# A fourth PSUM bank for the transposed scores, shared with the fillers, and all eight score matmuls of a step ahead of the weighing of the values

## The chip, the cores and the metric

The kernel runs on one core of a Trainium2 chip, in one launch. The metric is the device time of that core in microseconds. The engines are named as the profile names them: PE (matmuls; PEld is its loading of weights), DVE, ACT, POOL and SP, which issues nearly all DMAs.

## What is computed

One layer of a transformer with adaptive normalisation, on `x` of 4 batches x 1024 tokens x 256 features: an attention of 16 heads of 16 features each, then a recurrent cell over the four batches in place of a feed-forward net. Cut to what matters:

```python
mod = (silu(c) @ wmod).reshape(4, 6, 1, 256)              # shifts, scales, gates per batch
h = layernorm(x) * (1 + ca) + sa
Q, K, V = heads(h @ Wq.T + bq), heads(h @ Wk.T + bk), heads(h @ Wv.T + bv)
probs = softmax(Q @ K.T / sqrt(16))                        # 1024 x 1024 for each head
probs = probs * where(arange(1024) == 0, 0.5, 1.0)         # the first key counts half
x = x + ga * (merge(probs @ V) @ Wo.T + bo)
h = layernorm(x) * (1 + cb) + sb
c = c0                                                     # then, over the steps t of the first axis of h:
    f, i = sigmoid(h[t] @ wf.T + c @ uf.T + bf), sigmoid(h[t] @ wi.T + c @ ui.T + bi)
    g = tanh(h[t] @ wc.T + c @ uc.T + bc)
    c = f * c + i * g
x = x + gb * tanh(h @ wo.T + c_final @ uo.T + bo)
```

The kernel takes the four batches as the steps of the recurrence, and the 1024 tokens as its batch.

## The kernel before

**Steps.** Attention of a batch runs over 8 pairs of heads and, in each, over 8 tiles of 128 keys: 64 steps (`STEPS`), numbered i, four such phases one behind the other (batch 0 `first`, batches 1 and 2 `mid`, batch 3 `last`), a prologue ahead (`before`) and a tail behind (`after`). In each step PE computes the following.

- E, four matmuls (`exponents`, L425): transposed scores of 128 keys by 512 queries into the PSUM banks `scoresT`, for the two heads and the two halves of the queries. The row maxima are part of the operands already. ACT takes the exponential of each into `probs` (L638).
- M, four matmuls (`max_scores`, L411): the scores of 128 queries by 512 keys of a pair of heads 13 steps ahead (`LEAD`), into the banks `scores`. DVE takes the row maximum of each (`maximum`, L747). The last 13 steps of batch 3 have no M.
- W (`weigh_values`, L444): values times the `probs` of the step before, four matmuls into four strips of 32 partitions of the bank `acc`. In the profile each is two records, so W has eight.
- F, a filler in most steps (`fill`): one piece of the projections, transposes and gates of the batch before, of the normalisation of the batch after, or of the softmax's own: `norm` (in steps with i % 8 == 2) and `maxT` (i % 8 == 4). Long fillers are `qk`, `v`, `wo`, `pre` and `gate`; short ones are the transposes `oT`, `hT`, `h2T` and `norm`.

E and M have contractions of 51 and 48 rows. The two heads lie in partitions 0 to 63 and 64 to 127, so two neighbours in the order use different halves of the rows.

**Order.** There is no scheduler: each engine has its own hand-written program, and semaphores tie them. On PE a step reads E0 E1, M0 M1, W, E2 E3, M2 M3, F (`steps`, L572 to L589). ACT takes the four exponentials of a step, then reads the filler if it is one of ACT's (`BY_ACT`). DVE takes the four maxima, then reads the filler if it is one of its own (`norm`, `v`, `wo`, `pre`), then does work on normalisations and gates (`steps`, L931 to L968).

**Banks.** Of eight PSUM banks three are `scoresT` and three `scores`, each a ring: the n-th matmul of its kind waits for the reading of the one three before (`freed`, L194). One is `acc`, one `aux`. Every filler of a step goes into `aux` and waits until the filler before it is read (`fill`, L484 to L496); in the last 13 steps every other one goes to `scores[0]`. Prologue and tail use all seven other than `acc` in turn (`turns`).

**The start of the cell.** `from_c0` (L536) multiplies the first state with the three recurrent matrices, 24 matmuls of one column (L544), in step 61 of batch 0, from the split weights `w_hi` and `w_lo`; DVE adds the biases.

Of the kernel before, what the change touches and what calls it, by code (L numbers as in the profile page):

```python
# [18 lines left out]
F32 = mybir.dt.float32  # L19
# [17 lines left out]
BANKS = 3  # L37
RING = 4
# [33 lines left out]
FIRST_CELL = 61  # L72
# [21 lines left out]
class Phase:  # L94
# [8 lines left out]
    def __init__(self, b, base, split_base, qkv, post, plan=None):  # L103
        self.b, self.base, self.split_base, self.qkv, self.post = b, base, split_base, qkv, post
        self.by_turns = plan is not None
        self.plan = self.of_steps() if plan is None else plan
        self.order, n = {}, [0, 0]
        for _, name, k in self.plan:
            self.order[name, k] = tuple(n)
            n[name in BY_ACT] += 1  # L110
        self.size = tuple(n)
        self.places = [self.place(n) for n in range(len(self.plan))] if self.by_turns else []

        late = [(name, k) for i, name, k in self.plan if i is not None and not maxima_run(self, i)]
        self.beside = late[1::2]
        self.late = late
        self.features = [(name, k) for _, name, k in self.plan if name in FEATURES]
        self.at = {step: (name, k) for step, name, k in self.plan}

    def of_steps(self):  # L120
# [7 lines left out]
        if not self.post:  # L128
            plan.append((FIRST_CELL, "from_c0", 0))
# [13 lines left out]
    def place_before(self, n):  # L143

        same = [m for m in range(n) if self.places[m] == self.places[n]]
        return self.plan[same[-1]][1:] if same else None

# [15 lines left out]
def planned(*parts):  # L163
# [4 lines left out]
                   ("mod_rows", range(4)), ("qk", range(4, 8)), ("maxT", [GROUPS - 1]))  # L168
# [43 lines left out]
def adaln_layer(nc, x, w_all, cols_in, rows_in, cT, wmod_in, pieces, x1_spill, pre_spill, out):  # L212
    ctx = ExitStack()
    with ctx:
# [163 lines left out]
        def bank(ph, name, k):  # L378

            if (name, k) in ph.beside:  # L380
                return scores[0]
            return turns[ph.places[sum(ph.order[name, k])]] if ph.by_turns else aux
# [14 lines left out]
        def _(pe):  # L397
# [15 lines left out]

            def exponents(ph, i, n):
# [3 lines left out]
                m = 4 * i + n  # L418
# [5 lines left out]
                wait_past(pe, exp_done, freed(m, 4 * STEPS * ph.b + m))  # L424
                mm(scoresT[m % BANKS][:, :], k_of(slot, h)[0:ROWS, kt * P:(kt + 1) * P],  # L425
# [58 lines left out]
            def fill(ph, name, k):  # L484
                n = [(a, c) for _, a, c in ph.plan].index((name, k))
                back = 2 if (name, k) in ph.late[1:] else 1
                if ph.by_turns and ph.place_before(n):
                    wait_read(ph, *ph.place_before(n))
                elif (name, k) in ph.beside[:1]:
                    pe.wait_ge(scores_used, 4 * STEPS * BATCH)  # L490
                elif not ph.by_turns and n >= back:

                    wait_read(ph, *ph.plan[n - back][1:])
                elif n == 0:
                    wait_past(pe, act_read, ph.base[1])
                    wait_past(pe, dve_read, ph.base[0])  # L496
# [39 lines left out]
                elif name == "from_c0":  # L536
                    pe.wait_ge(w_split, 4)
                    pe.wait_ge(columns_in, 16)
                    for gate in range(GATES):
                        for et in range(DT):  # L540
                            col = gate * DT + et
                            for n in range(2 * DT):
                                w, dt = (w_hi, w_lo)[n // DT], n % DT
                                one = mm(dst[:, col:col + 1],  # L544
                                         w.bitcast(F32)[:, UF + gate, dt, et * P:(et + 1) * P],
                                         cols[:, C0, dt:dt + 1], start=(n == 0), stop=(n == 2 * DT - 1))
# [81 lines left out]
        def _(act):  # L628
            run = nc.scalar.activation

            def exponentials(ph, i):
# [3 lines left out]
                for n, (h, qh) in enumerate(T_ORDER):  # L635
                    m = 4 * i + n
                    act.wait_ge(scoresT_full, 4 * STEPS * ph.b + m + 1)
                    run(probs[:, i % 2, h, qh * HALF:(qh + 1) * HALF], scoresT[m % BANKS],  # L638
# [6 lines left out]
            def evacuate(ph, name, k):  # L645
# [37 lines left out]
                elif name == "gate":  # L683
# [7 lines left out]
                    if ph.b == 1:  # L691

                        if k == 0:
                            act.wait_ge(dve_read, first.read("from_c0", 0))
# [43 lines left out]
        def _(dve):  # L738
# [100 lines left out]
            def evacuate(ph, name, k):  # L839
# [4 lines left out]
                if name == "from_c0":  # L844
                    for gate in range(GATES):
                        one = v.scalar_tensor_tensor(first_bias[:, gate, :], src[:, gate * DT:(gate + 1) * DT],
                                                     1.0 if gate == 2 else 0.5, cols[:, BF + gate, :], ALU.mult, ALU.add)
                    one.then_inc(dve_read, 1)
# [173 lines left out]
            for i in range(STEPS - LEAD, STEPS):  # L1022
# [5 lines left out]
                for n in range(4):  # L1028
                    maximum(before, i, n)
                if (hp, kt) == (GROUPS + 1, 0):  # L1030
# [33 lines left out]
        def _(pool):  # L1064
# [114 lines left out]
            def steps(ph):  # L1179
                for i in range(STEPS):  # L1180
# [250 lines left out]
```

## Time and profile before

| | |
|---|---|
| runs shown | 1118.82 and 1136.98 us, median 1127.9 us |
| the profiled execution's own time | 1129.26 us |
| its span | 1127.4 us |
| PE, PEld | 1052.4 us (93%), 520.1 us (46%) |
| DVE | 863.4 us (77%) |
| ACT | 658.3 us (58%) |
| POOL | 286.6 us (25%) |
| mean granted TensorE clock | 0.938 of full speed |

A row of the timeline has the start and length in microseconds, the engine, the line of the kernel, the operation, output and inputs with their sizes, and how many instructions it merges; in brackets, how long the engine was idle before it and who ended that. PE's matmuls are pipelined, so the lengths of neighbours overlap; the distance from one start to the next is what counts. The granted clock is 1.00 at 2.4 GHz and 0.50 at 1.2 GHz.

### The profile page before, as it was taken

How to read it: one execution, taken by the hardware profiler on the slowest of the kernel's cores; microseconds unless marked ns; L12 is line 12 of the kernel's file. 1: busy time of each engine (PE TensorE's matmuls, PEld its weight loads, DVE VectorE, ACT ScalarE, POOL GpSimd, SP SyncE). 2: the span in 40 equal slices, each digit the busy share in tenths (PEclk: the TensorE clock that was granted, in tenths of full speed). 3: DMA queues.
4: the chain of work that ended last, by engine and by line, in shares of the span. 5: the costliest groups of instructions: out<-in, count | busy, mean ns of one | idle time of the engine just before them, and what ended most of it. 6: DMA issues, size and time to landing. Idle time of an engine off the chain costs nothing.

```text
span 1127.4 us, 16390 instructions
## 1 busy us (share of the span) xinstructions
PE 1052.4 (93%) x5864; PEld 520.1 (46%) x5864; DVE 863.4 (77%) x1652; ACT 658.3 (58%) x1227; POOL 286.6 (25%) x283
## 2 busy tenths in 40 slices
PE   5899999999999999999999999999999999998792
PEld 4643344433534444444344454555343334554681
DVE  6586977888599889888799887686778997612657
ACT  3114776677475767767567767555666776565131
POOL 4200144970122441100333412000320011103225
PEclk9955999999699999999799999999989999998896
DMA  7850124122210341221512321011212110005006
GB/s 256 182 120 3 42 78 124 36 71 40 87 31 23 104 134 38 54 63 44 108 30 67 134 74 55 25 48 35 72 29 67 31 29 2 19 21 188 19 1 205
DMA packets 58145, 78.55 MB, mean 70 GB/s; under 512 B 20816, under 2 KB 39120, under 8 KB 57040
## 3 DMA queue, kind: packets, MB, share of 16 engines
q1 hardware_dynamic: 57872, 77.11, 23.9%
q8 instruction: 47, 0.77, 0.3%
q10 hardware_dynamic: 192, 0.39, 0.2%
q14 instruction: 34, 0.28, 0.1%
HBM read 44.97 MB, written 27.26 MB: 64 GB/s over the span
## 4 chain that ended last, share of the span: by engine, by line
PE 71%; DVE 16%; issue 7%; POOL 2%; DMA 2%; ACT 2%; POOLq 0%; ACTq 0%; SPq 0%; DVEq 0%
PE acc L444 19%; PE scoresT L425 17%; PE scores L411 13%; DVE max_half L747 8%; PE aux L458 4%; PE aux L460 3%; PE aux L459 3%; PE aux L468 2%; PE aux L477 2%; PE aux L470 1%; PE aux L469 1%; ACT probs L638 1%; PE aux L544 1%; PE aux L501 1%; DVE max_parts L769 1%
## 5 line engine op out<-in xcount | busy, mean ns | idle before, releaser
L747 DVE TENSOR_REDUCE max_half<-scores 128x1 f32<-128x512 f32 x1024 | 643.5, 683 | 155.3 <-PE scores L411 154.7
L638 ACT ACTIVATE probs<-scoresT 128x512 f32<-128x512 f32 x1024 | 551.3, 598 | 250.3 <-PE scoresT L425 250.3
L411 PE MATMUL scores<-stack 48*128 48x512 f32 x1024 | 299.6, 449 | 19.2 <-DVE max_half L747 16.7
L425 PE MATMUL scoresT<-stack 51*128 51x512 f32 x1024 | 293.6, 509 | 7.9 <-ACT probs L638 7.5
L444 PE MATMUL acc<-probs,v_now 128*32 128x512 f32 x2048 | 288.5, 636 | 2.3 <-ACT probs L638 1.2
L425 PEld LDWEIGHTS scoresT<-stack 51*128 51x128 f32 x1024 | 114.3, 190 | 306.9 <-ACT probs L638 241.5
L411 PEld LDWEIGHTS scores<-stack 48*128 48x128 f32 x1024 | 148.7, 197 | 79.8 <-DVE max_half L747 72.0
L444 PEld LDWEIGHTS acc<-probs,v_now 128*32 128x32 f32 x2048 | 41.5, 110 | 81.3 <-issue 71.3
L1082 POOL TENSOR_SCALAR f_hi<-whole 128x512 fp32r<-128x512 f32 x36 | 22.3, 621 | 183.7 <-ACT whole L668 121.0
L1176 POOL TENSOR_SCALAR cell<-cell_sum 128x1024 f32<-128x1024 f32 x8 | 8.4, 1048 | 201.0 <-DVE cell_sum L837 201.0
L458 PE MATMUL aux<-f_hi,w_hi 128*128 128x512 f32 x122 | 54.1, 444 | 1.3 <-POOL cell_lo L1102 1.3
L460 PE MATMUL aux<-f_hi,w_lo 128*128 128x512 f32 x122 | 48.1, 394 | 0.0
L459 PE MATMUL aux<-f_lo,w_hi 128*128 128x512 f32 x122 | 47.8, 392 | 0.0
L696 ACT ACTIVATE gates<-aux,cols 128x512 f32<-128x512 f32 x23 | 15.8, 689 | 53.7 <-PE aux L460 53.7
L1084 POOL TENSOR_TENSOR f_lo<-whole,f_hi 128x512 fp32r<-128x512 f32 x36 | 46.2, 1282 | 3.0
L1073 POOL TENSOR_SCALAR parts<-whole 128x512 fp32r<-128x512 f32 x28 | 17.4, 621 | 110.7 <-ACT whole L677 103.5
L468 PE MATMUL aux<-w_hi,f_hi 128*128 128x256 f32 x148 | 45.0, 304 | 0.0
L1148 POOL TENSOR_TENSOR rstd<-var_eps,minus_half 128x4 f32<-128x4 f32 x16 | 16.4, 1023 | 107.6 <-DVE var_eps L786 107.2
L469 PE MATMUL aux<-w_lo,f_hi 128*128 128x256 f32 x148 | 41.2, 279 | 0.0
L470 PE MATMUL aux<-w_hi,f_lo 128*128 128x256 f32 x148 | 41.1, 278 | 0.0
L835 DVE SCALAR_TENSOR_TENSOR gates<-gates 128x512 f32<-128x512 f32 x16 | 12.3, 768 | 35.2 <-ACT gates L696 35.2
L1075 POOL TENSOR_TENSOR parts<-whole,parts 128x512 fp32r<-128x512 f32 x28 | 35.9, 1283 | 2.3
(203 smaller groups left out, 1065.2 us busy)
## 6 DMA issues: line engine op xcount, KB each, us to landing
stack<-halves SPq DMA_DIRECT2D x378, 64.0 KB, 2.9
halves<-parts SPq DMA_DIRECT2D x32, 512.0 KB, 2.9
x<-in_x SPq DMA_DIRECT2D x4, 1024.0 KB, 6.9
xn<-in_x SPq DMA_DIRECT2D x3, 1024.0 KB, 5.9
x_spill<-x SPq DMA_DIRECT2D x3, 1024.0 KB, 4.6
pre_spill<-attn SPq DMA_DIRECT2D x12, 256.0 KB, 2.0
stack<-pre_spill SPq DMA_DIRECT2D x3, 1024.0 KB, 6.9
probs<-x_spill SPq DMA_DIRECT2D x12, 256.0 KB, 6.0
```

Source lines behind the costliest of these rows:

```text
L411: mm(scores[m % BANKS][:, :], q_of(slot, h)[0:STACK, kt * P:(kt + 1) * P], k_of(slot, h)[0:STACK, kh * HALF:(kh + 1) * HALF], start=True, ...
L425: mm(scoresT[m % BANKS][:, :], k_of(slot, h)[0:ROWS, kt * P:(kt + 1) * P], q_of(slot, h)[0:ROWS, qh * HALF:(qh + 1) * HALF], start=True, s ...
L444: one = mm(acc[j:j + 32, :], v_now[:, kt, head * VW:head * VW + 32], probs[:, (i - 1) % 2, h, qh * HALF:(qh + 1) * HALF], start=(kt == 0), ...
L458: mm(dst, w1, hi[:, dt, :], start=begin, stop=False)
L459: mm(dst, w1, lo[:, dt, :], start=False, stop=False)
L460: one = mm(dst, w2, hi[:, dt, :], start=False, stop=end)
L468: mm(by_token(dst)[:, c, :], f_hi[:, dt, t], w_hi[:, u, dt, :], start=(dt == 0), stop=False)
L469: mm(by_token(dst)[:, c, :], f_hi[:, dt, t], w_lo[:, u, dt, :], start=False, stop=False)
L470: one = mm(by_token(dst)[:, c, :], f_lo[:, dt, t], w_hi[:, u, dt, :], start=False, stop=(dt == DT - 1))
L638: run(probs[:, i % 2, h, qh * HALF:(qh + 1) * HALF], scoresT[m % BANKS], ACT.Exp).then_inc(exp_done, 1)
L747: v.tensor_reduce(max_half[:, hp % 2, col:col + 1], scores[m % BANKS][:, :], AX.X, ALU.max).then_inc(scores_used, 1)
L1084: g.tensor_tensor(f_lo[:, dt, half], whole[:, k % 2, :], f_hi[:, dt, half].bitcast(F32), ALU.subtract).then_inc(split_features, 1)
```

## The change

The bank `aux` becomes a fourth bank of the ring `scoresT`. In a phase the four E of a step and its filler take turns in that ring of four (`turn_of_banks`, `take_turn`): each waits for the reading of what stood in its bank before, an exponential or a filler. In the last 13 steps of batch 3, which have no M, the fillers go round the three banks `scores`. M keeps its ring of three.

On PE a step now reads E0 E1, M0 M1, E2 E3, M2 M3, W, F.

`from_c0` leaves step 61 of batch 0. It is now three fillers of the prologue, one for each gate, among the 13 steps that hold M alone, and multiplies with the weights as they came from memory (`raw[2]`, in the buffer of `cell`), so 12 matmuls instead of 24. POOL waits for the last of them before it splits those weights.

The diff, without lines that only pass on a name:

```diff
+TURNS = 4
@@ class Phase
+    def turn_of_banks(self):
+        if self.by_turns:
+            return []
+        at = {i: (name, k) for i, name, k in self.plan}
+        ring = []
+        for i in range(STEPS):
+            ring += [4 * i + n for n in range(4)]
+            if i in at and at[i] not in self.late:
+                ring.append(at[i])
+        return ring
+
+    def turn(self, user):
+        n = self.ring.index(user)
+        return (n - len(self.ring)) % TURNS, self.ring[n - TURNS] if n >= TURNS else None
@@ PROLOGUE
-                   ("mod_rows", range(4)), ("qk", range(4, 8)), ("maxT", [GROUPS - 1]))
+                   ("mod_rows", range(4)), ("qk", range(4, 8)), ("from_c0", range(GATES)), ("maxT", [GROUPS - 1]))
@@ PSUM
-        scoresT = [pb(f"scoresT{i}", [P, HALF]) for i in range(BANKS)]
+        scoresT = [pb(f"scoresT{i}", [P, HALF]) for i in range(TURNS)]
         scores = [pb(f"scores{i}", [P, HALF]) for i in range(BANKS)]
-        aux = pb("aux", [P, HALF])
-        turns = [aux] + scores + scoresT
+        turns = scoresT[3:] + scores + scoresT[:3]
@@ PE
+            def take_turn(ph, user):
+                place, prior = ph.turn(user)
+                if prior is None:
+                    wait_past(pe, exp_done, 4 * STEPS * ph.b - TURNS + place + 1)
+                elif isinstance(prior, int):
+                    wait_past(pe, exp_done, 4 * STEPS * ph.b + prior + 1)
+                else:
+                    wait_read(ph, *prior)
+                return scoresT[place]
@@ fill
-                elif not ph.by_turns and n >= back:
-                    wait_read(ph, *ph.plan[n - back][1:])
+                elif not ph.by_turns:
+                    take_turn(ph, (name, k))
@@ from_c0
-                    pe.wait_ge(w_split, 4)
+                    pe.wait_ge(rest_in, 48)
+                    lo, hi, src = raw[2]
+                    u = src.rearrange("p (u t d) -> p u t d", u=hi - lo, t=DT)
+                    for et in range(DT):
+                        for dt in range(DT):
+                            one = mm(dst[:, et:et + 1], u[:, UF - lo + k, dt, et * P:(et + 1) * P], cols[:, C0, dt:dt + 1],
+                                     start=(dt == 0), stop=(dt == DT - 1))
@@ steps
                 for i in range(STEPS):
-                    for n in (0, 1):
-                        exponents(ph, i, n)
-                    if maxima_run(ph, i):
-                        for n in (0, 1):
-                            max_scores(ph, i, n)
+                    for half in range(2):
+                        for n in (2 * half, 2 * half + 1):
+                            exponents(ph, i, n)
+                        if maxima_run(ph, i):
+                            for n in (2 * half, 2 * half + 1):
+                                max_scores(ph, i, n)
                     if prior or i:
                         weigh_values(ph, i)
-                    for n in (2, 3):
-                        exponents(ph, i, n)
-                    if maxima_run(ph, i):
-                        for n in (2, 3):
-                            max_scores(ph, i, n)
                     if i in ph.at:
                         fill(ph, *ph.at[i])
@@ POOL
                         split_weights(1)
+                        pool.wait_ge(full, before.full("from_c0", GATES - 1))
                         split_weights(2)
```

PE's order in a step of batch 0 that has the filler `norm`, before the change; `scoresT` rows are E, `scores` rows M, `acc` rows W, and the number behind a name is its bank:

```order
L425 MATMUL scoresT0<-stack 128x512 [waits exp_done]
L425 MATMUL scoresT1<-stack 128x512 [waits exp_done]
L411 MATMUL scores0<-stack 128x512 [waits scores_used]
L411 MATMUL scores1<-stack 128x512 [waits scores_used]
L444 MATMUL acc<-probs,v_now 32x512 [waits exp_done]
L444 MATMUL acc<-probs,v_now 32x512 x3
L425 MATMUL scoresT2<-stack 128x512 [waits exp_done]
L425 MATMUL scoresT0<-stack 128x512 [waits exp_done]
L411 MATMUL scores2<-stack 128x512 [waits scores_used]
L411 MATMUL scores0<-stack 128x512 [waits scores_used]
L501 MATMUL aux<-ident,o_raw 128x128 [waits acc_used,act_read]
L501 MATMUL aux<-ident,o_raw 128x128 x3
```

The same step on PE after the change:

```order
L451 MATMUL scoresT2<-stack 128x512 [waits exp_done]
L451 MATMUL scoresT3<-stack 128x512 [waits exp_done]
L428 MATMUL scores0<-stack 128x512 [waits scores_used]
L428 MATMUL scores1<-stack 128x512 [waits scores_used]
L451 MATMUL scoresT0<-stack 128x512 [waits exp_done]
L451 MATMUL scoresT1<-stack 128x512 [waits exp_done]
L428 MATMUL scores2<-stack 128x512 [waits scores_used]
L428 MATMUL scores0<-stack 128x512 [waits scores_used]
L470 MATMUL acc<-probs,v_now 32x512 [waits exp_done]
L470 MATMUL acc<-probs,v_now 32x512 x3
L530 MATMUL scoresT2<-ident,o_raw 128x128 [waits acc_used,exp_done]
L530 MATMUL scoresT2<-ident,o_raw 128x128 x3
```

The six rows of E and M that stood on both sides of W stand ahead of it now, and the filler has a bank of the ring and waits for an exponential in place of the filler before it. The fourth M of the step still takes the bank of the first (`scores0`).

In the prologue, on PE among the steps that hold M alone, after the change (before it there were M rows only):

```order
L428 MATMUL scores0<-stack 128x512 [waits scores_used]
L428 MATMUL scores1<-stack 128x512 [waits scores_used]
L572 MATMUL scoresT2<-cols,cell 128x1 [waits columns_in,rest_in,act_read]
L572 MATMUL scoresT2<-cols,cell 128x1 x3
L428 MATMUL scores2<-stack 128x512 [waits scores_used]
L428 MATMUL scores0<-stack 128x512 [waits scores_used]
L428 MATMUL scores1<-stack 128x512 [waits scores_used]
L428 MATMUL scores2<-stack 128x512 [waits scores_used]
L572 MATMUL scoresT3<-cols,cell 128x1 [waits columns_in,rest_in,act_read]
L572 MATMUL scoresT3<-cols,cell 128x1 x3
```

Three such groups of four stand there, one behind each of three steps of four M.

## Rows read from the trace of the kernel before

**Rows 1.** Timeline, PE, a step of batch 1 with a long filler.
```profile
400.17 0.50 PE L425 MATMUL scoresT<-stack 51*128 51x512 f32 x2
...
400.82 1.07 PE L444 MATMUL acc<-probs,v_now 128*32 128x512 f32 x8
401.82 0.50 PE L425 MATMUL scoresT<-stack 51*128 51x512 f32 x2
...
402.48 0.50 PE L458 MATMUL aux<-f_hi,w_hi 128*128 128x512 f32 x1
...
404.06 0.50 PE L425 MATMUL scoresT<-stack 51*128 51x512 f32 x2
```

**Rows 2.** Timeline, PE, PEld and DVE, batch 0 around a step without a filler.
```profile
218.96 0.50 PE L425 MATMUL scoresT<-stack 51*128 51x512 f32 x2
...
219.53 0.40 PE L425 MATMUL scoresT<-stack 51*128 51x512 f32 x1
219.73 2.48 DVE L747 TENSOR_REDUCE max_half<-scores 128x1 f32<-128x512 f32 x4 [0.46 <-PE scores L411]
...
220.13 0.49 PE L425 MATMUL scoresT<-stack 51*128 51x512 f32 x1 [0.21 <-ACT probs L638]
...
220.47 0.18 PEld L411 LDWEIGHTS scores<-stack 48*128 48x128 f32 x1 [0.15 <-DVE max_half L747]
...
220.90 1.07 PE L444 MATMUL acc<-probs,v_now 128*32 128x512 f32 x8
```

**Rows 3.** Timeline, PE, starts of other fillers and of the E behind each.
```profile
406.37 0.66 PE L501 MATMUL aux<-ident,o_raw 128*128 128x128 f32 x4
...
406.96 0.50 PE L425 MATMUL scoresT<-stack 51*128 51x512 f32 x2
...
413.53 0.24 PE L504 MATMUL aux<-ident_bf,max_parts 128*48 128x128 bf16 x1
...
413.70 0.84 PE L425 MATMUL scoresT<-stack 51*128 51x512 f32 x2
...
694.11 0.51 PE L458 MATMUL aux<-f_hi,w_hi 128*128 128x512 f32 x1
...
697.08 0.50 PE L425 MATMUL scoresT<-stack 51*128 51x512 f32 x2
```

**Rows 4.** Timeline, PE: E0 of steps 10 (batch 0), 0, 0, 0 and 51 (batch 3).
```profile
119.54 0.40 PE L425 MATMUL scoresT<-stack 51*128 51x512 f32 x1
...
308.02 0.80 PE L425 MATMUL scoresT<-stack 51*128 51x512 f32 x2 [0.84 <-ACT probs L638]
...
542.80 0.49 PE L425 MATMUL scoresT<-stack 51*128 51x512 f32 x2 [0.17 <-ACT probs L638]
...
798.11 0.49 PE L425 MATMUL scoresT<-stack 51*128 51x512 f32 x2 [0.17 <-ACT probs L638]
...
982.51 0.50 PE L425 MATMUL scoresT<-stack 51*128 51x512 f32 x2
```

**Rows 5.** Timeline, DVE, batch 1: reading of the filler wo0, first maxima behind it.
```profile
339.76 0.69 DVE L883 TENSOR_TENSOR attn<-aux,mod_rows 128x512 f32<-128x512 f32 x1 [0.41 <-PE aux L470]
...
341.76 2.47 DVE L747 TENSOR_REDUCE max_half<-scores 128x1 f32<-128x512 f32 x4
```

**Rows 6.** Chain that ended last: start, us, what; the piece of `from_c0`.
```profile
289.56 8.87 PE aux L544 x48
```

**Rows 7.** Windows: stretch, length; each engine's busy us; then granted clock, DMA share, GB/s.
```profile
119.00:289.00 170.00, 165.46 (x984) 70.12 (x983) 146.34 (x284) 121.20 (x233) 76.61 (x88) 1.00 0.22 60
...
544.50:557.50 13.00, 13.00 (x50) 4.54 (x48) 6.80 (x11) 5.60 (x11) 6.52 (x5) 0.50 0.63 87
817.00:828.00 11.00, 11.00 (x48) 4.07 (x49) 5.86 (x11) 5.73 (x11) 2.02 (x3) 0.54 0.01 2
```

**Rows 8.** Timeline, PE, start of batch 0: E2 of two steps without a filler.
```profile
83.36 0.79 PE L425 MATMUL scoresT<-stack 51*128 51x512 f32 x2
...
87.95 0.80 PE L425 MATMUL scoresT<-stack 51*128 51x512 f32 x2
```

More of the change, by code:

```diff
@@ L114, in __init__ @@
         late = [(name, k) for i, name, k in self.plan if i is not None and not maxima_run(self, i)]
-        self.beside = late[1::2]
         self.late = late
+        self.ring = self.turn_of_banks()
         self.features = [(name, k) for _, name, k in self.plan if name in FEATURES]
@@ L127, in of_steps @@
                 plan.append((i, name, k))
-        if not self.post:
-            plan.append((FIRST_CELL, "from_c0", 0))
         for hp in range(GROUPS):
@@ L146, in place_before @@
         return self.plan[same[-1]][1:] if same else None
+    def turn_of_banks(self):
[7 more added lines that the diff above has]
+                ring.append(at[i])
+        assert all(isinstance(user, int) for user in ring[-TURNS:])
+        return ring
+    def turn(self, user):
+        n = self.ring.index(user)
+        return (n - len(self.ring)) % TURNS, self.ring[n - TURNS] if n >= TURNS else None
     def full(self, name, k):
@@ L378, in bank @@
         def bank(ph, name, k):
-            if (name, k) in ph.beside:
-                return scores[0]
-            return turns[ph.places[sum(ph.order[name, k])]] if ph.by_turns else aux
+            if ph.by_turns:
+                return turns[ph.places[sum(ph.order[name, k])]]
+            if (name, k) in ph.late:
+                return scores[ph.late.index((name, k)) % BANKS]
+            return scoresT[ph.turn((name, k))[0]]
         def qk_before(ph, name):
@@ L485, in fill @@
                 n = [(a, c) for _, a, c in ph.plan].index((name, k))
-                back = 2 if (name, k) in ph.late[1:] else 1
-                if ph.by_turns and ph.place_before(n):
+                if (name, k) in ph.late:
+                    turn = ph.late.index((name, k))
+                    if turn < BANKS:
+                        pe.wait_ge(scores_used, 4 * STEPS * BATCH)
+                    else:
+                        wait_read(ph, *ph.late[turn - BANKS])
+                elif not ph.by_turns:
+                    take_turn(ph, (name, k))
+                elif ph.place_before(n):
                     wait_read(ph, *ph.place_before(n))
-                elif (name, k) in ph.beside[:1]:
-                    pe.wait_ge(scores_used, 4 * STEPS * BATCH)
-                elif not ph.by_turns and n >= back:
-                    wait_read(ph, *ph.plan[n - back][1:])
                 elif n == 0:
@@ L536, in fill @@
                 elif name == "from_c0":
-                    pe.wait_ge(w_split, 4)
+                    pe.wait_ge(rest_in, 48)
                     pe.wait_ge(columns_in, 16)
[L539 to L546, printed above, removed]
+                    lo, hi, src = raw[2]
[4 more added lines that the diff above has]
+                                     start=(dt == 0), stop=(dt == DT - 1))
                 elif name == "pre":
@@ L637, in exponentials @@
                     act.wait_ge(scoresT_full, 4 * STEPS * ph.b + m + 1)
-                    run(probs[:, i % 2, h, qh * HALF:(qh + 1) * HALF], scoresT[m % BANKS],
+                    run(probs[:, i % 2, h, qh * HALF:(qh + 1) * HALF], scoresT[ph.turn(m)[0]],
                         ACT.Exp).then_inc(exp_done, 1)
@@ L693, in evacuate @@
                         if k == 0:
-                            act.wait_ge(dve_read, first.read("from_c0", 0))
+                            act.wait_ge(dve_read, before.read("from_c0", GATES - 1))
                         bias = first_bias[:, gate, et:et + 1]
@@ L844, in evacuate @@
                 if name == "from_c0":
[L845 to L848, printed above, removed]
+                    v.scalar_tensor_tensor(first_bias[:, k, :], src[:, 0:DT], 1.0 if k == 2 else 0.5, cols[:, BF + k, :],
+                                           ALU.mult, ALU.add).then_inc(dve_read, 1)
                 if name == "norm":
@@ L1029, in _ @@
                     maximum(before, i, n)
+                _, name, k = before.plan[BESIDE_SCORES + min(i - (STEPS - LEAD), 7)]
+                if name == "from_c0":
+                    evacuate(before, name, k)
                 if (hp, kt) == (GROUPS + 1, 0):
```

5 lines of the change are left out of this document (1 added, 4 removed).

## Prediction

> **What bounds the kernel now.** I read the profile in this order: the page's first part, the timeline of one step with a filler and of one without, the granted clock by stretch, and the starts of the batches. PE is by far the busiest engine, with DVE next (the table above), so closing PE's gaps can save little, and a new gap on PE costs its full length unless something else was late already.
>
> Call the four matmuls of L425 in a step E0 to E3, those of L411 M0 to M3, the weighing of the values (L444) W, and the filler F. A step with a long F (six matmuls of 512 columns) is now two bursts of four with W between them [rows 1]: E0 at 400.17, W at 400.82, E2 at 401.82, F at 402.48, the next E0 at 404.06. That is 0.65 + 1.00 + 0.66 + 1.58 = 3.89 us with no wait in it: the maxima of M0 and M1 are taken during W, those of M2 and M3 during F. A step without F lacks that second cover [rows 2]: E2, E3, M2, M3 and the next step's E0, E1, M0, M1 stand in one row of eight. It begins at 218.96 and W starts at 220.90, so the eight take 1.94 us, not 2 x 0.66. Two waits are in there: the eight's fourth E (220.13) waits for ACT, because E has three banks, and its fourth M (its weights load at 220.47) waits for DVE, because M has three banks too. DVE had been idle 0.46 us and started 0.77 us after the row of eight began, one maximum takes 2.48 / 4 = 0.62 us, and M's weights are loaded right behind it; 0.43 us later W starts. So the last of the two waits to end is DVE's.
>
> **What the change does, part by part.** *The order.* All eight now stand together in every step, and W and F come behind [rows 1, 2]. Wherever a step has an F, two covered bursts become one row of eight whose fourth M needs the bank of M0 of the same step. The sibling bank that the change adds is E's; M keeps three. The wait for ACT goes; the wait for DVE, the later of the two, stays. Therefore I price each row of eight at the 1.94 us of rows 2. Lower bound: no wait at all, about 0.57 + 0.66 = 1.23 us (an undisturbed four is 0.66 in rows 1; in rows 2 the next E follows 0.57 us behind the first, at 219.53). Upper bound: 1.94 plus whatever makes DVE late, priced below. I take 1.94, because DVE was already idle when that row's first M landed, so a longer rest for DVE cannot start it sooner.
>
> W to the next E is 1.00 us [rows 1]; W to F has no row, and I give it the same 1.00. A step after the change is then 1.94 + 1.00 = 2.94 us plus F. From [rows 3], F is 0.59 us for a transpose or norm (406.37 to 406.96), 0.17 for maxT (413.53 to 413.70), and 2.97 for a gate that also has the cell's operands (694.11 to 697.08); a long F is 1.58 [rows 1]. So: long 4.52, gate with cell 5.91, short 3.53, maxT 3.11, none 2.94.
>
> Counting fillers in the plan and comparing with the starts of the batches [rows 4]: Batch 0, steps 10 to 63 (the ten before run at the low clock with hardly any filler; I leave them as they are), has 12 long, 11 short, 7 maxT, 24 none: 54.2 + 38.8 + 21.8 + 70.6 = 185.4 us; now 308.02 - 119.54 = 188.5. That is -3.1, the removal of `from_c0` from step 61 included. Batch 1 has 32 long, 20 short, 8 maxT, 4 none, 251.9 us; now 234.8: +17.1. Batch 2 has 20 long, 12 gates with cell, 20 short, 8 maxT, 4 none, 268.6; now 255.3: +13.2. Batch 3 to step 50 has 6 long, 6 gates with cell, 15 short, 6 maxT, 18 none, 187.1; now 184.4: +2.7.
>
> Sum +30. The gain is in it as well: what F waits for the single `aux` bank today, and every other stall of the present steps, is part of "now" and not of the new sum. The last 13 steps have no M; I leave them and the tail unchanged.
>
> *DVE late.* The work that DVE does between a step's M3 and the next M0 has slack in the new order only until 0.77 us into the next step, since F ends with the step. The reading of a filler by DVE (0.69 us) just fits; what follows it in the same step does not. Today in batch 1 DVE reads wo0 at 339.76, as soon as PE has filled it and thus as the next step begins, does the moments, and takes that step's first maximum at 341.76 [rows 5]: 2.0 us later and not 0.77, so some 1.3 us late. In the new order all of that lengthens the row of eight. I count for a full batch: two such steps (wo0, wo1) 2.7; wo3, v0 and v1 with a normalisation behind them 2.4; the sum of gates behind pre0 1.4; three more sums or products of gates behind short steps 2.6; eight norms at 0.3, 2.4. That is 11.5, twice 23; 2.5 in batch 0 and 4.5 in batch 3. Sum +30; between 0 (made up in long steps) and 45.
>
> *The ring.* E3 now waits for the filler of the step before to be read, and behind it on PE stand M2, M3 and W. The reading ends some 0.7 to 0.8 us into the step (0.69 us long, rows 5), and M3 waits until about 1.5 us anyway, so this costs nothing while DVE is on time; where DVE is late it is the same lateness, counted above.
>
> *`from_c0`.* It leaves step 61, where its 48 matmul records took 8.87 us [rows 6]. It comes back as 24, cut in three, among M-only steps of the prologue. Bounds: 0 (PE waits for DVE there) and 24/48 x 8.87 = 4.4 us; I take +2, as each piece delays the next M and DVE has at most three banks of lead. The weights that it now reads are among SP's first transfers. On DVE it adds three tiny operations, on POOL a wait at step 36 for something done long before.
>
> *The clock.* It stands at 1.00 from 119 to 289, with a row of eight and its waits in most steps, and at 0.50 from 544.5 to 557.5, where a batch begins [rows 7]. The new pauses are those of the first stretch, so I keep the high level, and allow two low stretches at the starts of batches: about 2.5 steps each, 1.65 us a step (from 83.36 to 87.95 at the low level, 4.59 us [rows 8], against 2.94). +8.
>
> Sum: 30 + 30 + 8 + 2 = +70 us on the profiled execution's 1129.3: **1199 us**. Against the median of the runs shown, 1127.9, the profiled execution is 0.1% high; the two runs lie 1118.8 to 1137.0, so the base itself is known to about 9 us.
>
> **The rivals.** *A, faster: the wait for DVE does not appear*, so that eight take 1.23 us. The 154 long, gate and short steps save 0.71 us each (109 us); the 79 others only 0.37, since four maxima take 2.48 us and a step can't be under some 2.57 (29 us): 1199 - 138 = 1061 us. For it speaks that PE leaves the small-row shape of E and M twice in a step with F today (for W and for F) and only once afterwards. The Trainium skill, "TensorEngine Tiling (Array Packing)", section Key Properties, says that changing the tiling mode drains TensorE; in the rows a four costs 0.66 with a change behind it and about 0.57 without. Against it: M0's maximum cannot end before 0.77 + 0.62 = 1.39 us, whatever PE does, and M3 stands in order ahead of W. It decides where the row of eight would last over 1.39 us by itself. Chance 0.07.
>
> *B, no change that can be told:* the wait is half covered (eight in about 1.6 us: 154 x 0.34 = 52 us less) and DVE's lateness is partly made up. 1199 - 52 - 10 = 1137 us. No row shows such cover. Chance 0.06.
>
> *C, slower still: the clock falls in more places.* In batch 3 it fell in the middle of the fillers too (0.54 over 817 to 828 [rows 7]), behind steps in which PE waited long. The late-DVE steps make such waits at some ten places; at 5 us each, 1199 + 50 = 1249 us. The Trainium skill, "TensorE: Matmul & The Clock Gate", section "A second HAM failure mode: psum-queue depth-cycling", reports a kernel whose clock swings because PE pauses briefly in every iteration for its banks, which is what each new row of eight does. By that rule much of the kernel would be at the low level; here the trace disagrees for 170 us, the stretch 119 to 289 at 1.00. Chance 0.17.
>
> **How the numbers follow.** Forecast 0.70, A 0.07, B 0.06, C 0.17. The forecast's own range is 1161 (30 + 2, no lateness, no dips) to 1230 (lateness at its upper bound, two dips more). Left out at the bottom are A and B; the range from 1155 to 1245 takes in about half of C. A measurement of this kernel can tell about 2%, 23 us, from no change: faster 0.07, same 0.06, slower 0.87.
>
> **What would show it.** In the changed kernel's timeline a step with a long F should be 4.5 us: W 1.94 us behind E0, with M3's weights waiting for DVE `max_half` about 0.77 + 0.62 us behind E0; PE's wait for that releaser should grow by roughly 100 us in the list of waits. The waits of E for ACT should be gone. Batch 1 should take 260 to 270 us, not 235. No long stretch of tiny matmuls should stand at the end of batch 0. I am wrong if W stands less than 1.5 us behind E0 in filler steps, if PE's order on the chip lets W or F go ahead of the waiting M3, or if the clock falls through most of a batch.

## The result, and the profile after

| | before | after |
|---|---|---|
| median of the runs | 1129.88 us (10 runs, 1112.49 to 1136.98) | **1206.73 us** (11 runs, 1199.51 to 1215.43) |
| ratio | | **1.077**, 95% interval 1.071 to 1.084 |
| the profiled execution | 1129.26 us | 1206.83 us |
| its mean granted clock | 0.938 | 0.949 |

The kernel became 7.7% slower; 1199 us was forecast, inside 1155 to 1245. The ratio takes only those runs of the kernel before that lie within 1.5% of its fastest, so it is above the 1.068 of the two medians. The loss is 77 us between the medians, 78 between the profiled executions and 86 by the ratio, where 70 was forecast. In the changed kernel E stands in L451, M in L428, W in L470, the maximum in L770 and the exponential in L661.

The first part of the page after the change (busy microseconds, share of the span, instructions), and the granted clock in 40 slices:

```profile
PE 1099.3 (91%) x5840; PEld 555.2 (46%) x5840; DVE 854.0 (71%) x1652; ACT 645.5 (54%) x1227; POOL 286.7 (24%) x283
...
PEclk9959999999968999999989999999898999999796
```

PE's share of the longer span fell from 93 to 91%, DVE's from 77 to 71%. PE's busy time itself grew by 47 us, though it has no more matmuls than before: two that run side by side are counted once (a pair of E takes 0.50 us, at 412.92 below), while M2 and M3, 0.39 us for the two at 402.16 in the kernel before, now start one behind the other (0.82 us, at 414.11). So part of the wait lies inside PE's busy time. The list of waits (engine and line, releaser: microseconds in total, times, longest) for PE and its weight loads, first of the kernel before, then of the changed one, in each case PE's and then PEld's:

```profile
PE scores L411 <- DVE max_half L747: 16.7, 32, 1.1
...
PEld scoresT L425 <- ACT probs L638: 241.5, 353, 0.8
PEld scores L411 <- DVE max_half L747: 72.0, 176, 1.5
```

```profile
PE scores L428 <- DVE max_half L770: 56.0, 115, 1.5
...
PEld scores L428 <- DVE max_half L770: 166.9, 277, 1.9
...
PEld scoresT L451 <- ACT probs L661: 42.2, 55, 0.8
```

E's wait for ACT fell from 241.5 to 42.2 us, and M's wait for DVE grew from 88.7 to 222.9 (PE and PEld together). The weights of the fillers now wait for ACT too (43.6 us in L484), but that is hidden under W: the filler below starts 1.00 us behind W, just as E2 does in [rows 1]. Where M's wait lies in a step shows in the timeline of PE, PEld and DVE over a step of batch 1 with a long filler (it answers to [rows 1]):

```profile
412.92 0.50 PE L451 MATMUL scoresT<-stack 51*128 51x512 f32 x2
...
414.11 0.82 PE L428 MATMUL scores<-stack 48*128 48x512 f32 x2
414.86 1.07 PE L470 MATMUL acc<-probs,v_now 128*32 128x512 f32 x8
415.86 0.50 PE L484 MATMUL scoresT<-f_hi,w_hi 128*128 128x512 f32 x1
...
417.44 0.50 PE L451 MATMUL scoresT<-stack 51*128 51x512 f32 x2
...
413.69 2.48 DVE L770 TENSOR_REDUCE max_half<-scores 128x1 f32<-128x512 f32 x4 [1.55 <-PE scores L428]
...
413.76 0.18 PEld L451 LDWEIGHTS scoresT<-stack 51*128 51x128 f32 x1 [0.32 <-ACT whole L700]
...
414.43 0.18 PEld L428 LDWEIGHTS scores<-stack 48*128 48x128 f32 x1 [0.37 <-DVE max_half L770]
```

E0 at 412.92, W at 414.86: the row of eight takes 1.94 us, then 1.00 for W and 1.58 for the filler, 4.52 in all, where [rows 1] have 3.89. DVE starts 0.77 us behind E0, its first maximum of 0.62 us ends at 414.31, and M3's weights are loaded at 414.43. E3's weights (413.76) wait for the filler of the step before to be read by ACT, but M3, two places further on, waits longer.

The starts of E0 answer to [rows 4]: step 0 of batch 0, step 10, step 0 of batches 1, 2 and 3, step 51 of batch 3 (timeline, PE).

```profile
80.22 0.79 PE L451 MATMUL scoresT<-stack 51*128 51x512 f32 x1
...
113.22 0.50 PE L451 MATMUL scoresT<-stack 51*128 51x512 f32 x2
...
300.88 0.50 PE L451 MATMUL scoresT<-stack 51*128 51x512 f32 x2
...
577.16 0.50 PE L451 MATMUL scoresT<-stack 51*128 51x512 f32 x2
...
862.18 0.79 PE L451 MATMUL scoresT<-stack 51*128 51x512 f32 x2
...
1060.31 0.50 PE L451 MATMUL scoresT<-stack 51*128 51x512 f32 x2
```

And the windows (stretch, length; busy of PE, PEld, DVE, ACT, POOL; granted clock, DMA share, GB/s), which answer to [rows 7]:

```profile
90.00:332.00 242.00, 226.58 (x1311) 97.89 (x1309) 198.66 (x392) 162.56 (x318) 89.54 (x100) 1.00 0.23 61
332.00:367.00 35.00, 31.28 (x130) 15.79 (x128) 20.52 (x44) 10.63 (x22) 5.88 (x5) 0.66 0.02 5
...
861.00:868.00 7.00, 7.00 (x30) 2.68 (x23) 3.57 (x6) 2.99 (x6) 6.92 (x6) 0.52 0.42 96
```

For 242 us, with a row of eight and its wait in every step, the clock stays at its high level, 2.4 GHz. It falls where DVE is late: steps 9 to 14 of batch 1 (332.3 to 372.8) last 7.44, 6.46, 7.02, 5.66, 7.45 and 6.43 us. How that begins is seen on DVE, POOL and PE at step 9 (timeline):

```profile
332.44 0.69 DVE L904 TENSOR_TENSOR attn<-scoresT,mod_rows 128x512 f32<-128x512 f32 x1 [1.37 <-PE scoresT L496]
...
333.21 1.27 POOL L1187 TENSOR_TENSOR x<-attn,x 128x512 f32<-128x512 f32 x1 [2.63 <-DVE attn L904]
333.45 1.06 DVE L809 TENSOR_SCALAR var_eps<-mean_var 128x4 f32<-128x4 f32 x1
334.43 2.47 DVE L770 TENSOR_REDUCE max_half<-scores 128x1 f32<-128x512 f32 x4
...
335.16 0.50 PE L428 MATMUL scores<-stack 48*128 48x512 f32 x1 [1.24 <-DVE max_half L770]
335.59 1.94 PE L470 MATMUL acc<-probs,v_now 128*32 128x512 f32 x8
```

DVE reads wo0 at 332.44 and does the moments of a normalisation, so its first maximum starts at 334.43, 2.09 us behind E0 (332.34) in place of 0.77; in [rows 5] it was 2.00 us. PE stands for 1.24 us, and W behind it takes 1.94 us in place of 1.07: the low level. The low stretch at 861 (batch 3 begins at 862.18) stands behind such a wait as well, of 1.10 us at 860.34, in the last step of batch 2.

### The profile page after: what moved, and what is told of

The parts are those of the page before. It is cut to its first block, busy times and chain, and to the rows that moved or that the text cites. A ratio compares the mean times of both kernels' runs of the same rounds, so it can differ in the third digit from the quotient of the medians.

```text
span 1205.0 us, 16344 instructions
## 1 busy us (share of the span) xinstructions
PE 1099.3 (91%) x5840; PEld 555.2 (46%) x5840; DVE 854.0 (71%) x1652; ACT 645.5 (54%) x1227; POOL 286.7 (24%) x283
## 4 chain that ended last, share of the span: by engine, by line
PE 72%; DVE 22%; issue 3%; DMA 2%; POOL 1%; ACT 1%; POOLq 0%; ACTq 0%; SPq 0%; DVEq 0%
PE acc L470 19%; PE scores L428 15%; PE scoresT L451 13%; DVE max_half L770 13%; PE scoresT L484 4%; PE scoresT L486 3%; PE scoresT L485 3%; PE scoresT L494 2%; PE scoresT L503 2%; PE scoresT L530 2%; PE scoresT L495 2%; PE scoresT L496 2%; DVE xn L815 1%; PE scores L484 1%; PE scores L486 1%
## 5 line engine op out<-in xcount | busy, mean ns | idle before, releaser
L770 DVE TENSOR_REDUCE max_half<-scores 128x1 f32<-128x512 f32 x1024 | 635.0, 682 | 186.7 <-PE scores L428 186.5
L661 ACT ACTIVATE probs<-scoresT 128x512 f32<-128x512 f32 x1024 | 527.6, 604 | 209.5 <-PE scoresT L451 209.4
L428 PE MATMUL scores<-stack 48*128 48x512 f32 x1024 | 333.9, 439 | 57.9 <-DVE max_half L770 56.0
L451 PE MATMUL scoresT<-stack 51*128 51x512 f32 x1024 | 297.7, 469 | 0.8 <-DVE v_next L894 0.6
L470 PE MATMUL acc<-probs,v_now 128*32 128x512 f32 x2048 | 284.6, 629 | 0.5 <-ACT probs L661 0.5
L428 PEld LDWEIGHTS scores<-stack 48*128 48x128 f32 x1024 | 149.8, 193 | 172.7 <-DVE max_half L770 166.9
L451 PEld LDWEIGHTS scoresT<-stack 51*128 51x128 f32 x1024 | 129.0, 188 | 159.2 <-issue 46.1
L470 PEld LDWEIGHTS acc<-probs,v_now 128*32 128x32 f32 x2048 | 40.9, 109 | 66.4 <-ACT probs L661 46.4
L484 PE MATMUL scoresT<-f_hi,w_hi 128*128 128x512 f32 x138 | 61.8, 448 | 6.6 <-issue 3.3
L494 PE MATMUL scoresT<-w_hi,f_hi 128*128 128x256 f32 x164 | 53.4, 326 | 3.5 <-DVE f_lo L836 3.5
L486 PE MATMUL scoresT<-f_hi,w_lo 128*128 128x512 f32 x138 | 54.9, 398 | 0.0
L485 PE MATMUL scoresT<-f_lo,w_hi 128*128 128x512 f32 x138 | 54.7, 396 | 0.0
L484 PEld LDWEIGHTS scoresT<-f_hi,w_hi 128*128 128x128 f32 x138 | 26.2, 190 | 57.6 <-ACT probs L661 43.6
L494 PEld LDWEIGHTS scoresT<-w_hi,f_hi 128*128 128x128 f32 x164 | 34.5, 210 | 37.4 <-ACT probs L661 20.1
L495 PE MATMUL scoresT<-w_lo,f_hi 128*128 128x256 f32 x164 | 49.1, 299 | 0.0
L496 PE MATMUL scoresT<-w_hi,f_lo 128*128 128x256 f32 x164 | 48.7, 297 | 0.0
```

The lines of the kernel that those rows point to most:

```text
L428: mm(scores[m % BANKS][:, :], q_of(slot, h)[0:STACK, kt * P:(kt + 1) * P], k_of(slot, h)[0:STACK, kh * HALF:(kh + 1) * HALF], start=True, ...
L451: mm(take_turn(ph, 4 * i + n)[:, :], k_of(slot, h)[0:ROWS, kt * P:(kt + 1) * P], q_of(slot, h)[0:ROWS, qh * HALF:(qh + 1) * HALF], start=T ...
L470: one = mm(acc[j:j + 32, :], v_now[:, kt, head * VW:head * VW + 32], probs[:, (i - 1) % 2, h, qh * HALF:(qh + 1) * HALF], start=(kt == 0), ...
L484: mm(dst, w1, hi[:, dt, :], start=begin, stop=False)
L485: mm(dst, w1, lo[:, dt, :], start=False, stop=False)
L486: one = mm(dst, w2, hi[:, dt, :], start=False, stop=end)
```

## The experiments

The theory on trial: M3's wait for DVE, made by the order, is the whole loss; the fourth bank buys next to nothing, because it is not in the ring that waits; DVE's lateness adds to it, and the clock falls behind the longest of these waits. The rivals: the new ring itself costs time; the wait is another one (ACT, or PE's own length); or the clock falls for a reason of its own.

**1. Undo the order, keep the ring and the prologue's `from_c0`.**

```diff
 # steps on PE, after the change
-  E0 E1 M0 M1 E2 E3 M2 M3, W, F
+  E0 E1 M0 M1, W, E2 E3 M2 M3, F
```

> The changed kernel with one thing undone: W stands between the two halves of E and M again; the ring of four for E and fillers, and from_c0 in the prologue, stay. Theory (the loss is the order: the fourth M of a row of eight waits for DVE): fours of 0.66 us come back in steps with a filler, a long step is 3.9 us, and what is left are the small gains, so 1090 to 1115 us against 1130 of before. Rival (the loss is the ring: E waits for fillers to be read, and the order is harmless): stays near 1200 us.

Measured 1115.4 us, ratio 0.991 [0.987, 0.995], at the upper edge of what was expected. The whole loss is the order's: 1206.7 - 1115.4 = 91 us. And the ring brings no gain here. Starts of E0 from step to step in batch 1 agree with the kernel before in nearly every class, the first steps aside, where the clock fell differently (means of 4.38 us for `wo`, 4.15 for `qk`, 4.17 for `gate` in both kernels), so no filler had been waiting on `aux` at a cost.

**2. The order alone, and 3. `from_c0` alone**, each in the kernel before.

```diff
 # 2: steps on PE
-  E0 E1 M0 M1, W, E2 E3 M2 M3, F
+  E0 E1 M0 M1 E2 E3 M2 M3, W, F
 # 3: the prologue's fillers
-  ("qk", range(4, 8)), ("maxT", ...)
+  ("qk", range(4, 8)), ("from_c0", range(GATES)), ("maxT", ...)
```

> The kernel before with only the order changed (all eight of E and M, then W, then F); fillers keep the bank aux, E its three banks, from_c0 its place in step 61. Theory (order): W 1.94 us behind E0 in nearly all steps, total 1205 to 1235 us. Rival (ring): the wait for aux and the order cost nothing more, 1120 to 1145 us.

> The kernel before with only from_c0 moved into the prologue. Step 61 of batch 0 falls from 11.6 to some 2.9 us and the two steps behind it lose their low clock: -10 to -16 us, with +2 to +4 in the prologue, so 1113 to 1122 us. If the prologue's tiny matmuls let the clock come back later in batch 0, no gain.

Measured 1227.0 us, ratio 1.088 [1.081, 1.095], and 1113.8 us, ratio 0.988 [0.983, 0.992]. The order alone costs 98 us, `from_c0` alone brings 15. The waits of PE with the order alone:

```profile
PE scoresT L425 <- ACT probs L634: 82.3, 246, 0.6
PE scores L411 <- DVE max_half L743: 17.3, 28, 1.1
```

With three banks for E it is now E3 that waits, for ACT, and M3 behind it mostly finds its bank free (timeline, PE, a long step of batch 1 that begins at 412.19):

```profile
413.53 0.50 PE L425 MATMUL scoresT<-stack 51*128 51x512 f32 x1 [0.38 <-ACT probs L634]
```

In this kernel's timeline a long step is 4.59 us (412.19 to 416.78) with W 2.00 us behind E0, in place of 4.52 and 1.94. So the fourth bank does take the wait for ACT away, and under it lies DVE's, 0.06 us shorter; over some 230 steps that is 14 us. By the medians 1227.0 - 1206.7 = 20 us, less 15 for `from_c0`, leave 5; the runs of these kernels spread over 14 to 16 us, so the medians can't tell 5 from 14. In experiment 3 step 61 takes 2.61 us in place of 11.56, and the three steps behind it 9.4 in place of 13.6. In the old order the bank is worth nothing: 1113.8 us without it (experiment 3), 1115.4 with it (experiment 1).

**4. Halve the suspected wait:** in the changed kernel each maximum is taken over 256 of its 512 columns.

```diff
-  v.tensor_reduce(max_half..., scores[m % BANKS][:, :], AX.X,
+  v.tensor_reduce(max_half..., scores[m % BANKS][:, 0:HALF // 2], AX.X,
```

> The changed kernel, but each maximum on DVE reads only the first 256 of the 512 scores of its bank; the maxima over the other half of the keys are left out, PE's and ACT's work is the same. Theory (the fourth M waits for the first one's maximum on DVE): one maximum takes some 0.35 instead of 0.65 us, so W stands about 1.6 us behind E0 instead of 1.94, 0.3 us less in each of some 230 steps, and late-DVE steps shrink too: 1110 to 1140 us. Rival (eight small-row matmuls in a row cost 1.94 us by themselves): unchanged, 1195 to 1210 us.

Measured 1124.5 us, ratio 1.003 [0.998, 1.007]: 82 us came back, by DVE's work alone. The timeline of a long step of batch 1 (PE, then DVE):

```profile
364.93 0.50 PE L451 MATMUL scoresT<-stack 51*128 51x512 f32 x2
...
366.61 1.07 PE L470 MATMUL acc<-probs,v_now 128*32 128x512 f32 x8
...
369.20 0.50 PE L451 MATMUL scoresT<-stack 51*128 51x512 f32 x2
...
365.69 1.60 DVE L770 TENSOR_REDUCE max_half<-scores 128x1 f32<-128x256 f32 x4 [2.00 <-PE scores L428]
```

DVE starts 0.76 us behind E0 as before, and W stands 1.68 us behind E0 in place of 1.94. Steps without a filler have 1.67 too (2.67 us in all), so it is not a filler's reading that sets it: one maximum became 0.22 us shorter (1.60 / 4 = 0.40 in place of 0.62) and the row of eight 0.26.

**5. Hide the wait under W:** W ahead of the last two M.

```diff
-  E0 E1 M0 M1 E2 E3 M2 M3, W, F
+  E0 E1 M0 M1 E2 E3, W, M2 M3, F
```

> The changed kernel with W put one place earlier: E0 E1 M0 M1 E2 E3, W, M2 M3, F. Theory (the fourth M waits for the first one's maximum): W now covers that wait, so a long step is 3.9 to 4.0 us and the total 1095 to 1130 us. Rival (rows of many small-row matmuls cost by themselves, or the ring does): 1180 us or more.

Measured 1169.0 us, ratio 1.036 [1.031, 1.041]: a miss, some 40 us above the top of what was expected. The timeline of a long step shows why (ACT, PE and PEld):

```profile
394.73 0.50 PE L451 MATMUL scoresT<-stack 51*128 51x512 f32 x2
...
394.84 0.69 ACT L704 ACTIVATE whole<-scoresT,cols 128x512 f32<-128x512 f32 x1 [1.65 <-PE scoresT L486]
...
395.58 0.18 PEld L451 LDWEIGHTS scoresT<-stack 51*128 51x128 f32 x1 [0.32 <-ACT whole L704]
...
396.00 1.07 PE L470 MATMUL acc<-probs,v_now 128*32 128x512 f32 x8
...
399.01 0.50 PE L451 MATMUL scoresT<-stack 51*128 51x512 f32 x2
```

M3's wait is hidden, but E3 now waits for ACT to read the filler of the step before (until 394.84 + 0.69 = 395.53), which puts W 1.27 us behind E0. The two pairs of small-row matmuls with W between them take 1.27 + 1.00 + 0.42, and the step is 4.28 us, not 3.9. This is the price of the shared ring, invisible in the changed kernel because M3's wait lay over it.

**6. Give the extra bank to M instead**, with the new order: M has a ring of four, E and the fillers share three.

```diff
-BANKS = 3   # M
-TURNS = 4   # E and fillers
+BANKS = 4
+TURNS = 3
```

> The order of the changed kernel, but the fourth bank goes to M: M has a ring of four, E and the fillers share three. Theory: the wait for DVE goes and E3 now waits for the exponential of E0 of its own step, which ends 1.1 to 1.35 us behind E0, so W stands 1.7 to 1.95 us behind it: 1150 to 1205 us. Rival (the order costs whatever the banks): 1200 to 1210 us, with W at 1.94 and no wait for ACT in E3. If neither E nor M had to wait, 1.25 us and some 1070 us.

Two runs gave 1158.2 and 1176.3 us, within what was expected and 30 to 48 us below the changed kernel, but without an interval. Step lengths settle the question. A row of eight is still 1.90 to 2.00 us in about four of five steps (a long step 4.48 to 4.59), because E3 now waits for ACT, as in experiment 2 (list of waits, PEld, where M's wait for DVE no longer stands among the longest):

```profile
PEld scoresT L451 <- ACT probs L661: 141.7, 265, 1.0
```

But where DVE is late PE no longer waits for a maximum: step 9 of batch 1 has W at 1.91 us (342.30) behind E0 (340.39), with the maxima as late as ever, 2.10 us behind E0 (timeline, PE and DVE):

```profile
340.39 0.49 PE L451 MATMUL scoresT<-stack 51*128 51x512 f32 x2
...
341.51 1.06 DVE L809 TENSOR_SCALAR var_eps<-mean_var 128x4 f32<-128x4 f32 x1
...
342.30 1.07 PE L470 MATMUL acc<-probs,v_now 128*32 128x512 f32 x8
342.49 2.47 DVE L770 TENSOR_REDUCE max_half<-scores 128x1 f32<-128x512 f32 x4
```

So each of the two rings of three makes a row of eight last 1.9 us by itself; one bank more in either cannot free it. Four banks in both would make nine with `acc`, of eight that there are, so no run has that.

**7. Move DVE's late work:** the changed kernel with the moments of the next batch's normalisation two steps earlier (steps 6 and 7, behind transposes, not behind wo0 and wo1). **8.** The same in the kernel before, with `from_c0` moved as well.

```diff
-                    if ph.qkv and i in (8, 9):
-                        norm_moments(0, ph.b + 1, i - 8)
+                    if ph.qkv and i in (6, 7):
+                        norm_moments(0, ph.b + 1, i - 6)
```

> The changed kernel with the moments of the first normalisation taken two steps earlier on DVE and POOL (steps 6 and 7, whose fillers ACT reads, instead of 8 and 9, whose fillers DVE reads). Theory (late DVE lengthens the row of eight, and its long waits bring the low clock): steps 9 and 10 of batches 1 and 2 lose some 1.3 us each, and the low stretch at 332 to 367 goes, so 12 to 25 us less, 1182 to 1195 us. Rival (the low clock comes from elsewhere): 5 us less at most, 1200 to 1204 us, and the low stretch stays.

> The kernel before with from_c0 in the prologue and the moments two steps earlier: an attempt at a faster kernel. from_c0 alone gave 1114 us. Steps 8 to 12 of batches 1 and 2 wait some 1 to 2 us for DVE there: 2 to 5 us less, 1109 to 1112 us. If the moments only move the wait, 1114 us.

Measured 1203.4 us, ratio 1.071 [1.061, 1.082], and 1122.2 us, ratio 0.996 [0.990, 1.002]: by the totals the first hardly moved, as its rival said, and the second missed. In the steps of experiment 7 the mechanism shows all the same. The same steps as in the low stretch above, by the windows:

```profile
346.30:367.90 21.60, 20.03 (x122) 10.40 (x121) 17.32 (x33) 10.59 (x21) 3.84 (x3) 1.00 0.01 2
```

Where the changed kernel has 34.0 us at a clock of 0.65 (steps 9 to 13), these have 21.6 us at 1.00. Batch 1 shrank from 276.3 to 264.4 us. But batch 2 did not (285.3 against 285.0): its steps 9 and 10 shrank too (7.42 and 6.39 us to 4.51 and 3.52), but step 8 grew by 0.5, and its first three steps fell to the low clock (4.27, 4.59 and 5.60 us against 3.07, 2.94 and 3.52). And in this execution the clock fell early in the prologue, so E0 of batch 0 came at 89.4 us and not at 80.2. In experiment 8 the wait only moved: steps 9 and 10 of batch 1 shrank by 0.92 and 0.93 us against experiment 3, steps 7 and 8 grew by 1.57 and 1.40, where M's weights now wait (timeline, PEld, step 7):

```profile
333.86 0.18 PEld L408 LDWEIGHTS scores<-stack 48*128 48x128 f32 x1 [1.61 <-DVE max_half L742]
```

**9. The extra bank for M, and the old order.** Experiment 1's order with experiment 6's banks.

> Kernel before's order of a step (E0 E1 M0 M1, W, E2 E3 M2 M3, F), from_c0 in the prologue, and the extra bank given to M: M has a ring of four, E and the fillers share a ring of three. Compared with the kernel that has the same order and gives the bank to E and the fillers (1115.4 us). Theory (late DVE costs PE time through M's ring, also in the old order): the steps with a wait for a maximum behind a norm, wo or v filler get shorter by 0.3 to 1.2 us each, about 15 us in all, steps with a filler otherwise stay at 3.9 us, and the rows of eight without a filler stay near 1.9 us because E then waits for ACT: 1095 to 1105 us. Rival (PE makes DVE's lateness up in the covered steps, or E's shorter ring costs as much): 1110 to 1120 us.

Measured **1095.5 us**, ratio 0.979 [0.972, 0.986], the fastest of all. The ratio is against the kernel before and holds the gain of `from_c0` as well; against experiment 1 it is 0.979 / 0.991 = 0.988. M's waits for DVE fall away (PE and PEld, list of waits; experiment 1 has 28.0 and 101.5 us there), and E, in its ring of three with the fillers, now waits for DVE to read a filler (last line; experiment 1 has no such wait in its list).

```profile
PE scores L428 <- DVE max_half L774: 1.0, 2, 0.5
...
PEld scores L428 <- DVE max_half L774: 12.9, 39, 1.0
PEld scoresT L451 <- DVE o_tok L881: 26.1, 30, 1.3
```

Steps with a late DVE shrink as expected against experiment 1: wo1 4.83 to 3.92, pre1 4.78 to 3.92, gate3 5.23 to 4.41, v1 4.41 to 3.92. E's ring of three takes some of it back, h2T 3.10 to 3.35, maxT 2.49 to 2.85, and two steps in each middle batch much more, wo2 4.20 to 5.11 and hT2 3.40 to 4.25. From the start of batch 1 to the last E it is 707.9 us against 720.9 (998.60 - 290.75, 1013.63 - 292.77). So the spare bank was worth some 13 us in the ring whose reader runs late, and nothing in the other.

## Why the prediction was right, point by point

| stretch | predicted us | measured us |
|---|---|---|
| prologue | +2 | 80.22 - 76.22 = +4.0 |
| batch 0, steps 0 to 9 | 0 | 33.0 - 43.3 = -10.3 |
| batch 0, steps 10 to 63 | -3.1 + 2.5 | 187.7 - 188.5 = -0.8 |
| batch 1 | +17.1 + 11.5 | 276.3 - 234.8 = +41.5 |
| batch 2 | +13.2 + 11.5 | 285.0 - 255.3 = +29.7 |
| batch 3 to step 50 | +2.7 + 4.5 | 198.1 - 184.4 = +13.7 |
| clock, anywhere | +8 | in the rows above |
| last 13 steps; tail | 0 | -2.6; +2.4 |
| sum | +70 | +77.6 |

**The row of eight: right.** Where DVE is on time, long steps are 4.50 to 4.55, short 3.52, maxT 3.11, none 2.94, a gate with the cell 5.90, against 4.52, 3.53, 3.11, 2.94 and 5.91. The releaser, the distances (0.77 and 0.62 us) and the place were those of [rows 2], and experiment 4 shows the cause by halving the columns of a maximum. PE's and PEld's waits for the maximum grew by 39 + 95 us, where roughly 100 was forecast; E's waits for ACT should have gone, and 42 us of them stayed. The fit of 1.94 us is no accident: [rows 2] already held the very sequence that the change makes the rule.

**DVE late: right in size.** Measured as what W stands behind E0 beyond 1.94 us it is 2.5, 14.1, 12.2 and 7.2 us in the four batches. About 4 of that is the low clock's (W stands 2.72 us behind E0 in step 11 of batch 1 and 2.06 in the same step of batch 2, at the high clock), so some 32 for 30. The parts were less good. The norms were put at 0.3 each and cost about 0.1; the step behind wo2, which the count left out, cost 1.33.

**The clock: under-sized.** This is the term that failed. Two low stretches at the starts of batches, 8 us, were allowed; at the starts of batches 1 and 2 there is none to see (their first steps are 3.14, 2.94 and 3.07, 2.94 us), and the one at the start of batch 3 stands behind a late maximum. In the batches it fell behind DVE's late steps, which is where rival C put it. What the slow steps take from W to the next E beyond their nominal length adds up to 10.6 us in batch 1, 4.6 in batch 2 and 4.1 in batch 3, with the 4 above some 23 us for 8. This is why batch 1 took 276 us, above the 260 to 270 named as a sign. C's price of ten places by 5 us was too high: there are 14 such steps at some 1.7 us each. Experiment 7 speaks for the wait as the cause: with it gone from steps 9 to 11 the clock stays at 1.00 over steps 9 to 13. But that is one execution, and the link is not strict (last section).

**`from_c0`: right in kind, the prologue half-priced.** Step 61 shrank from 11.6 to 2.94 us. The pieces in the prologue (timeline, PE):

```profile
56.81 1.05 PE L572 MATMUL scoresT<-cols,cell 128*128 128x1 f32 x8
57.79 0.88 PE L428 MATMUL scores<-stack 48*128 48x512 f32 x3
...
59.75 1.86 PE L572 MATMUL scoresT<-cols,cell 128*128 128x1 f32 x8
```

The first runs at the high clock in 1.0 us to the next start, the other two at the low one in 1.8: 4.6 us for the three, just above the upper bound of 4.4, and 4.0 at the start of batch 0. They were not covered by PE's waits there, and experiment 3 shows the gain of the whole move, 15 us.

**The ring: right for this kernel, by cover only.** The wait of E3 for the filler was named and called hidden under M3's; it was. Experiment 5 shows the price when the cover goes.

**Luck.** The first ten steps were left as they are, but the clock came back at about 90 us and not 117, which gave 10 us. The change can't be credited with it: in the profiles here the clock falls between 42 and 60 us in the prologue of every kernel and comes back anywhere from 84 to about 140, in the new order (84 to 90 in three, later in three) as in the old. It paid for much of what the clock took elsewhere (23 us for 8): without it the sum would have been +88. In the working itself one bound does not come out: lateness at its upper bound and two dips more give 1199 + 15 + 8 = 1222, not 1230; the range that was named, 1155 to 1245, does not hang on it. The rivals: A falls with the releaser seen in every filler step; B with the steps' lengths; C happened in part.

## What to carry to other kernels

Before giving a spare bank to a ring, see which ring's wait ends last where PE stands, and with which reader's lateness; here, in the old order, M's ring with the late DVE gained some 1.2% from it and E's nothing. Before closing up matmuls of the same rings, price the longest row of them that results against the rings' depth, and look for that row in the profile of the present kernel; here the step without a filler had it. A wait priced at nothing because a longer one covers it comes due as soon as someone removes the longer one.

## What the runs showed of the hardware

**A tiny operation on DVE can last until POOL's neighbour ends.** L809 works on 4 elements a partition and takes 0.17 us as a median of its 16; beside POOL's L1187 (333.21 to 334.48) it takes 1.06 and ends with it at 334.51. The kernel before has this too (1.07 at 340.77), and so have experiments 6 and 8 (0.96 to 1.16). In experiment 7 it takes 0.17 at 338.33, where no operation of POOL runs as it starts, and 0.59 at 342.00, behind the start of one of POOL's of 0.62 at 341.95. A maximum beside a similar POOL operation is not longer: 2.48 us for four at 328.59, beside a POOL row of 1.28 us at 329.30. About 0.9 us of DVE's lateness in the wo steps is this. The Trainium skill, "SBUF — State Buffer", section "Who interferes with whom", says that DVE and GpSimd have one pair of ports in common under an exclusive lock, that a scalar operation on a tensor can need it and a reduction on trn2 can't; both rows agree.

**Short waits in every step left the clock high, single long ones mostly lowered it.** Over 90 to 332 us, with 0.4 us of wait in each step, it is 1.00. In the steps from 300 to 1060 us M waits over 1 us for a maximum 14 times (1.08 to 1.47 us); behind 11 of these the clock is low, behind three it stays at 1.00. In batch 2 (windows) it fell behind a wait of 1.24 us at 611.41 and not behind one of 1.26 at 629.86, in the second stretch. The same wait in the same step of two batches goes both ways: 1.19 us in step 49 was followed by the low level in batch 1 (515.44) and not in batch 2 (793.36), some 1.1 us in step 63 in batch 2 (860.34) and not in batch 1 (575.74).

```profile
612.00:623.00 11.00, 9.76 (x45) 4.77 (x37) 6.04 (x15) 2.09 (x5) 2.30 (x2) 0.69 0.00 0
623.00:636.00 13.00, 11.43 (x73) 5.84 (x70) 10.55 (x22) 6.43 (x13) 1.28 (x1) 1.00 0.01 3
```

What else decides it stays open. The Trainium skill's rule of bank cycling ("TensorE: Matmul & The Clock Gate", "A second HAM failure mode: psum-queue depth-cycling"), weighed in the prediction, would have had the clock swing over 90 to 332 us as well; these runs disagree for that stretch.
